# A table of gathers per round, and a ring of eight duos, in a DLRM tower with bilinear pair products

### What is the reference?

```python
e = jnp.stack([tbl_0[ids[:, 0]], ..., tbl_31[ids[:, 31]]], axis=1)   # 2048 x 32 x 64
p = e[:, ids_x, :]                            # 496 pairs i < j
q = e[:, ids_y, :]
pw = jnp.einsum('bpi,pij->bpj', p, L0_rec_w)
z = jnp.einsum('bpj,bpj->bp', pw, q)          # 2048 x 496
h = jnp.concatenate([z, dense_ctx], axis=1)   # 2048 x 512
h = jnp.maximum(h @ W_top1 + b_top1, 0.0)
h = jnp.maximum(h @ W_top2 + b_top2, 0.0)
y = h @ W_top3
```

### What was edited?

The fixed count of four gathers per round becomes a table with an entry for each of a tile's 32 rounds: 5 and 4 in turn for rounds 0 to 15, 4 for rounds 16 to 23, 3 for rounds 24 to 31. Tile 0, where it is paced at all, uses entry 0. The ring has 8 slots where it had 6; `ahead(n)` returns `G_SLOTS` from the 17th duo on. The rule that a gather must fit in the ring is the same.

```diff
-G_SLOTS = 6
+G_SLOTS = 8
...
-POOL_GATHERS = 4
+
+POOL_GATHERS = (5, 4) * 8 + (4,) * 8 + (3,) * 8
+assert sum(POOL_GATHERS) == 2 * SUBS * DUOS
...
                     paced = t > 0 or n > 10 * ROUND
-                    room = len([g for g in todo if g[0] < seen + ahead(g[0])])
-                    for _ in range(min(room, POOL_GATHERS) if paced else room):
+                    count = POOL_GATHERS[n // ROUND if t else 0] if paced else len(todo)
+                    while todo and count and todo[0][0] < seen + ahead(todo[0][0]):
+                        count -= 1
                         gather(*todo.pop(0))
```

### Where does the old version spend its time?

One profiled execution on the slowest core, in us unless ns is written; L12 is line 12 of the kernel. 1 busy time (PEld: TensorE's weight loads), 2 busy tenths in 40 slices (PEclk: granted clock), 3 DMA queues, 4 the chain that ended last, 5 costly groups with the idle time before them and its releaser, 6 DMA issues.

```text
span 886.8 us, 10279 instructions
## 1 busy us (share of the span) xinstructions
PE 780.3 (88%) x3816; PEld 287.2 (32%) x3816; DVE 592.5 (67%) x512; ACT 195.8 (22%) x333; POOL 587.6 (66%) x609
## 2 busy tenths in 40 slices
PE   0468747989978999999978999999987999999999
PEld 0122212333323333333323333333332333333333
DVE  0246626977867576688876676788877666789960
ACT  1223111131222122311222232221221222220002
POOL 6777777477787766677777757677787757661100
PEclk9979868999999999999999999999999999999999
DMA  4524559879898778889898778889899678888840
GB/s 135 189 50 97 120 112 214 201 174 217 173 241 189 168 155 185 178 196 232 172 241 185 145 161 185 178 191 237 178 231 204 136 167 179 178 178 173 166 84 1
DMA packets 40329, 150.65 MB, mean 170 GB/s; under 512 B 11284, under 2 KB 11668, under 8 KB 28248
## 3 DMA queue, kind: packets, MB, share of 16 engines
q0 software_dynamic: 29776, 114.33, 64.7%
q1 hardware_dynamic: 10504, 35.67, 11.6%
HBM read 52.43 MB, written 0.01 MB: 59 GB/s over the span
## 4 chain that ended last, share of the span: by engine, by line
PE 50%; POOL 25%; issue 12%; DMA 10%; DVE 2%; ACT 0%; POOLq 0%; DVEq 0%
PE main_ps L334 26%; POOL emb L235 22%; PE z_ps L359 11%; DMA prod<-prod 9%; PE x_ps L390 8%; POOL prod L247 3%; PE main_ps L390 2%; PE x_ps L314 2%; DVE prod L423 2%; DMA emb<-in_tbl,idx 1%; PE main_ps L335 0%; DMA idx<-in_ids 0%; ACT y_sb L479 0%; POOLq L232 0%; POOLq L246 0%
## 5 line engine op out<-in xcount | busy, mean ns | idle before, releaser
L423 DVE TENSOR_TENSOR prod<-main_ps,quad_t 128x1024 f32<-128x1024 f32 x448 | 521.9, 1217 | 170.6 <-PE main_ps L335 170.0
L235 POOL DMA_INDIRECT emb<-in_tbl,idx x512 | 495.7, 968 | 176.9 <-issue 147.9
L334 PE MATMUL main_ps<-e_t,w_sb 64*128 64x512 f32 x1024 | 492.1, 621 | 4.1 <-ACT e_t L446 4.1
L335 PE MATMUL main_ps<-e_t,w_sb 64*128 64x512 f32 x1024 | 492.1, 621 | 0.0
L334 PEld LDWEIGHTS main_ps<-e_t,w_sb 64*128 64x128 f32 x1024 | 186.4, 192 | 264.6 <-issue 191.5
L359 PE MATMUL z_ps<-prod,const_sb 128*32 128x512 f32 x1304 | 169.7, 613 | 58.3 <-DMA prod<-prod 51.6
L335 PEld LDWEIGHTS main_ps<-e_t,w_sb 64*128 64x128 f32 x1024 | 186.4, 192 | 0.0
L247 POOL DMA_DIRECT2D prod<-prod x93 | 91.9, 993 | 80.7 <-DVE prod L423 78.2
L423 DVE TENSOR_TENSOR prod<-main_ps,e_t 128x1024 f32<-128x1024 f32 x64 | 78.0, 1219 | 94.9 <-PE main_ps L335 94.9
L457 ACT ACTIVATE quad_t<-x_ps 32x512 f32<-32x512 f32 x224 | 131.2, 586 | 2.7
L446 ACT ACTIVATE e_t<-x_ps 128x512 f32<-128x512 f32 x64 | 38.2, 597 | 407.4 <-PE x_ps L314 407.4
(11 more groups left out here) (11 smaller groups left out, 24.3 us busy)
## 6 DMA issues: line engine op xcount, KB each, us to landing
prod<-prod POOLq DMA_DIRECT2D x93, 1024.0 KB
w_sb<-in_w SPq DMA_DIRECT2D x65, 512.0 KB, 7.2
emb<-in_tbl,idx POOLq DMA_INDIRECT x512
w_sb<-in_w SPq DMA_DIRECT2D x1, 1024.0 KB, 12.6
z_sb<-in_ctx SPq DMA_DIRECT2D x64, 2.0 KB
idx<-in_ids SPq DMA_DIRECT2D x1, 192.0 KB, 10.2
const_sb<-in_const SPq DMA_DIRECT2D x1, 125.0 KB, 2.1
idx<-in_ids SPq DMA_DIRECT2D x1, 64.0 KB, 1.9
```

The costliest lines, as they stand in the source:

```text
L235: pool.indirect_dma_start(out=emb[:, n % G_SLOTS, s, odd * EMBED:(odd + 1) * EMBED], out_offset=None, in_=tables[f], in_offset=bass.Indire ...
L334: nc.tensor.matmul(main_ps[:, slot, :], w_sb[LOW, u % W_SLOTS, :], even[LOW, 0, :], start=True, stop=True)
L335: nc.tensor.matmul(main_ps[:, slot + 1, :], w_sb[UP, u % W_SLOTS, :], odd[UP, 0, :], start=True, stop=True)\
L423: nc.vector.tensor_tensor(prod[:, s:s + 2, :], main_ps[:, slot:slot + 2, :], e_q, ALU.mult)\
```

### How long did it take before?

| | before |
|---|---|
| median of 3 | 888.18 us (887.89 to 888.24) |
| profiled execution, its own time | 888.54 us |
| span of its trace | 886.8 us |
| TensorE (PE) busy | 780.3 us, 88% |
| VectorE (DVE) busy | 592.5 us, 67% |
| GpSimd (POOL) busy | 587.6 us, 66% |
| TensorE idle, waiting for a fold to land | 51.6 us in 26 waits |
| TensorE idle, waiting for a gather to land | 40.8 us in 8 waits, all before 100 us |
| share of the chain that ended last | PE 50%, POOL 25%, issue 12%, DMA 10% |

### What was expected?

GpSimd was taken to bound the kernel around the change, in part of each tile. Tile 0's 18 us plus 2.5 at tile 1's start, less 2 hidden and 7 saved, made about +11 us on 888: 899 us, range 889 to 908.

### What happened to the run time?

New time over old: 1.0096, so slower.

Timed in turn with the kernel before, the change took 895.75 us (median of 10, 893.53 to 897.65) against 887.67 us (median of 10, 884.04 to 889.84): 1.0096 times as long, 95% interval 1.0077 to 1.0115. It is slower by 8.1 us. The profiled execution spans 896.6 us, 9.8 us more than the one before; its own time was 898.37 us, 2.6 us above the median of its kernel, while the profiled execution of the kernel before (888.54 us) lay 0.9 us above its own.

What follows compares the result with a forecast made beforehand.

Steps and rivals of the forecast that it cites:

- The main cause: Tile 0: by the table it takes entry 0, five gathers, in every paced round; the extra ones lie on the chain.
- The gathers done early there: Tile 0's early gathers come back only in tile 3, where GpSimd is not the limit and they are worth nothing.
- Its size: Tile 0, rounds 18 to 31: 14 more gathers at 1.28 us, 18 us, of which perhaps 2 are hidden.
- room held both versions equal until round 17: Tile 0: room in the ring keeps both kernels' gathers equal until round 17; only rounds 18 to 31 gather more.
- The two gathers at tile 1's start: Tile 1's first rounds take two gathers more, costing 2.5 us.
- The last quarters: Tiles 1 and 2: one gather less per round saves 0.6 to 0.8 us, some 6 us per tile, net about 3.5.
- The ring: Whole kernel: the ring's size costs nothing and no gather is ever waited for; only the pace counts.
- The rival: Fold DMAs have room, last quarters give 7.5 us net each, slack hides half of tile 0's extra gathers: 883 us; faster 0.13.

### Why was the prediction right, and where it was off?

The forecast was 899 us, slower; 895.75 us came, against 887.67 for the kernel before. The main cause it gave held. Three terms of its sum were too large, and because they did not all pull the same way, part of the closeness of the number is luck: the costs were put at 18.5 us and the runs show about 11.5, the gain was put at 7 us and they show about 4.

**The main cause: tile 0 gathers five per round where GpSimd is the bottleneck.** The table is indexed with entry 0, a five, in all paced rounds of tile 0. With the fives in tile 0 alone the kernel took 899.62 us against 888.13 of before in the same session, 11.5 us more; with tile 0 alone put back and the rest of the table kept it took 886.10 us, and the first MLP matmul (in round 4 of tile 1) ran at 289.94 us again, where the kernel before has 290.01. The gathers done early there are saved only in tile 3, whose stretch from round 4 to the last MLP took 169.56 to 169.58 us in every kernel measured. The prediction said both.

**Its size.** For tile 0 the prediction counted 14 extra gathers in rounds 18 to 31 at 1.28 us, 18 us, less 2 hidden: 16 us. The price per gather was right (1.25 us measured). The count was not: the step that failed is "room held both versions equal until round 17". The rule that a gather must fit in the ring, described as the same in both kernels, is not the same in the two loops. The old loop counted as room every waiting gather whose own limit allowed it, also those behind a gather whose limit did not; from the 17th duo on the limit is six slots instead of three, so it issued four gathers in round 16 that the new loop, which stops at the first that may not go, holds back. Rounds 17 to 31 then have 15 more, so over rounds 16 to 31 the old kernel issues 64 and the new one 75: eleven more. Moreover, the four gathers of round 16 made the old GpSimd pause for 3.69 us until TensorE had emptied a slot; the new one has shorter pauses there. From the fold of round 14 on, ten more gathers at 1.25 us make 12.5 us, and the traces show 11.55 us in the change and 11.35 with the fives in tile 0 alone. That agrees with the 11.5 us between the medians. The change's own trace shows 14.2 us at the first MLP matmul and the trace with the fives in tile 0 alone 11.2; 2.9 of these 3.0 us are there by round 14 of tile 0, up to which the two kernels are identical, so they are scatter between executions.

**The two gathers at tile 1's start** were put at 2.5 us. With whole folds they cost nothing that the traces show: from the last fold of tile 0 to the first MLP matmul pass 17.23 us with them and 17.26 without, where tile 0 has its fives, and with tile 0 as before the matmul ran at 289.94 us against 290.01.

**The last quarters.** The prediction gave 0.6 to 0.8 us per round, 6 us per tile, because the DMA engines are nearly full there, less 2.5 us for the extra gathers at the start of the next tile: 3.5 us net, 7 us in two tiles. In tile 1 GpSimd gained 1.2 us up to the fold of round 24 and 6.5 us from there to the fold of round 31 (36.5 instead of 43.1 us), about 1 us per round. The net was 2.7 and 1.7 us per tile, a sum of 4.4 where 7 was forecast; by the medians the table without its effect on tile 0 gained 2.0 us (886.10 against 888.13, within the noise) and 3.9 us (895.75 against 899.62). The reason for the deduction was the wrong one: not gathers at the next tile's start, but folds that queue. With half folds, where these gathers are issued too, the way from tile 1's last fold to the MLP took 15.5 us, with fours 16.0. The DMA share was already about 1 at four gathers; with folds 5.2 us apart instead of 6.15 they take longer to land, the last one of a tile 17.23 and 16.82 us where the kernel before shows 11.15, and 5.0 of the 6.5 us are paid back before the MLP begins. That the traffic of the folds is the cap is shown by halving the bytes of each: the same table then made the kernel 15.8 us faster than fours did (853.45 against 869.23 us) and the tiles 10.5 and 6.8 us shorter, down to 187.90 us each, in which TensorE is busy throughout. TensorE is the limit that comes next.

**The ring** was said to cost nothing: with eight slots and nothing else changed the kernel took 887.57 us against 888.13.

**The rival** (883 us, half of tile 0's gathers hidden and the full gain in the last quarters) failed on both legs with whole folds: of the 12.5 us of gathers after round 14 about 1 us was hidden, and the folds landed too late for the full gain.

### What carries over to other kernels?

Moving work of a fixed price between rounds pays only when it goes from a round where its engine ends last into one where it idles. A default entry of such a table (here entry 0 for the whole first tile) has to be priced like the rest. Work done early is worth only what it saves later, which at the end of this kernel was nothing. Count what each version of a loop really issues, round by round: a changed condition moved four gathers that the table didn't mention. Where an engine issues transfers, its pace may be all that keeps the queue short: before speeding it up, read the DMA share in that stretch and the time to landing, as the gain may come back as waiting for transfers. And when two kernels run identical code up to some point, compare their traces at that point first: a difference that is already there (3 us here) belongs to no later change.

### What did the runs show of the hardware?

A share of the DMA engines near 1 did not by itself make transfers late. With a fold every 6.15 us the last quarter ran at a DMA share of 1.03 in the window and folds on the chain landed after 9.94 and (in tile 2) 11.15 us; with a fold every 5.2 us the share was 0.99, nothing that one would notice, and the landing times rose to 17 and 18 us. The sign of the overload in these traces is the time to landing, not the share.

In the slowed part of tile 0 the granted clock of TensorE fell: 0.86 in 250 to 300 us in the change, a mean between its levels of 2.4 GHz (1.00) and 1.2 GHz, against 1.00 in that window before. In the 53 us ahead of it TensorE had been busy for 42.9 us, before the change for 47.8. TensorE was then busy for 38.2 of 50 us instead of 42.3. With the fives in tile 0 alone it fell alike, to 0.87. No run took the clock's part apart; GpSimd's delay in these rounds is accounted for by its gathers and pauses without it, and from its last fold to the first MLP matmul the slowed kernels take 0.5 us more than the kernel before (17.23 against 16.71).
